# First expert's shares applied after its products, one root for two norms, and a new instruction order

### Which function is being tuned?

```python
def _layernorm(x, g, b):
    m = jnp.mean(x, axis=-1, keepdims=True)
    v = jnp.var(x, axis=-1, keepdims=True)
    return (x - m) * jax.lax.rsqrt(v + 1e-5) * g + b

def _moe(x, Wrouter, W1, W2):
    ...
    logits = xf @ Wrouter
    topk_w, topk_idx = jax.lax.top_k(logits, 2)
    topk_w = jax.nn.softmax(topk_w, axis=-1)
    we = jnp.zeros((N, E), x.dtype).at[jnp.arange(N)[:, None], topk_idx].add(topk_w)
    def body(acc, expert):
        W1e, W2e, we_e = expert
        h = jax.nn.gelu(xf @ W1e, approximate=False)
        return (acc + we_e[:, None] * (h @ W2e), None)
    ...

h = h + _L1_attn_ref(_layernorm(h), ...)
x = _layernorm(h)
x = x + _attention(_layernorm(x, ln1_g, ln1_b), Wqkv, Wproj)
x = x + _moe(_layernorm(x, ln2_g, ln2_b), Wrouter, W1, W2)
h = h + x
```

### What was edited?

1. The down products of the first expert (blocks 0 to 5) take the GELU outputs without the shares, are issued five blocks after their up products (FIRST = 5), and start banks 0 and 1. When they are complete, VectorE multiplies both banks by the first expert's shares (a copy of bank 6 in SBUF) into SBUF, and the residual and the other seven experts begin the banks anew. VectorE adds the first expert's part at the end, where ScalarE copied one half before.
2. The root of the second of the two norms is computed from the variance of the first norm's input, 1 / sqrt(v (1 + eps) + eps^2), in place of statistics of the first norm's output, and the second norm reads the first norm's input.
3. ORDER is replaced ahead of the experts, on all four engines. Only a part of its lines is shown.

```diff
...
-        oproj2.1 oturn2.2 weight2.3 oproj2.2 turn6.0 oturn2.3 keep_oproj2_2.1 oproj2.3 keep_oproj2_3.1 keep_oturn2_1.1
-        keep_oproj2_2.1 keep_oturn2_2.1 turn6.1 keep_oturn2_1.1 turn6.2 keep_oturn2_3.2 turn6.3 logits.0 logits.1
-        logits.2 logits.3 keep_turn6_2.1 keep_logits_1.1
...
+        oproj2.2 oproj2.3 keep_oturn2_2.1 keep_oturn2_1.1 keep_oproj2_3.2 keep_oproj2_1.1 turn6.0 turn6.1
+        keep_oproj2_2.1 turn6.2 keep_oturn2_0.1 keep_oturn2_3.1 keep_oturn2_2.1 turn6.3 logits.0 logits.1 logits.2
+        logits.3
...
     "vector": """
...
-        logits_out.3 gelu_set.0
...
+        gated.2 gated.3 round2.2 round2.3 proj1_out.0 hturn_out.2 hturn_out.3 erf1.0 turn3_out.2 turn3_out.3 high0.3
+        high1.0 erf1.1 proj1_out.1 erf1.2 oturn1_out.0 gelu_set.0 erf1.3 oturn1_out.1 oturn1_out.2 turn5_out.0
+        turn5_out.1 high1.1 oturn1_out.3 rready.0 high1.2 proj2_out.0 turn5_out.2 turn5_out.3 exp2.0 proj2_out.1
+        turn2_out.0 exp2.1 high1.3 turn2_out.1 high2.0 high2.1 exp2.2 oturn2_out.0 exp2.3 high2.2 oturn2_out.1
+        turn2_out.2 turn2_out.3 oturn2_out.2 oturn2_out.3 high6.0 high6.1 high6.2 high2.3 high6.3 logits_out.0
...
     "gpsimd": """
-        bias.0 low0.0 root1.0 bias.1 root1.1 root1.2 root2.0 root2.1 low0.1 root1.3 rstd3.0 rstd3.1 root2.2 low0.2
-        root2.3 keys1.0 rstd3.2 rstd3.3 keys1.1 low0.3 low1.0 rstd4.0 rstd5.0 rstd4.1 rstd5.1 rstd4.2 rstd5.2 rstd4.3
-        rstd5.3 clear.0 low1.1 low1.2 low1.3 low2.0 low2.1 low2.2 low2.3 hx.0 rstd6.0 rstd6.1 hx.1 hx.2 rstd6.2 hx.3
-        rstd6.3 second.0
+        bias.0 bias.1 low0.0 root1.0 low0.1 root1.1 root1.2 root2.0 root2.1 low0.2 root1.3 rstd3.0 rstd3.1 root2.2
+        root2.3 keys1.0 rstd3.2 rstd3.3 keys1.1 rstd5.0 rstd5.1 rstd4.0 rstd4.1 rstd5.2 rstd5.3 rstd4.2 rstd4.3 low0.3
+        low1.0 low1.1 low1.2 low1.3 low2.0 low2.1 rstd6.0 low2.2 rstd6.1 hx.0 rstd6.2 rstd6.3 low2.3 hx.1 hx.2
+        second.0 hx.3 clear.0
     """,
...
+        web0 = put(r, "web0", [128, N], F32)
+        firstA = put(r, "firstA", [128, N], F32)
+        firstB = put(r, "firstB", [K1, N], F32)
+        firstC = put(r, "firstC", [K1, N], F32)
...
+            def root_again(i):
+                pool.wait_ge(*after(L5, "mv", i))
+                nc.gpsimd.tensor_tensor(rstd5[:, i:i + 1], vare5[:, i:i + 1], halfneg[:, :], ALU.pow
+                                        ).then_inc(LN[i]["rstd"], 1)
...
                 pe.wait_ge(RT["hx"], i + 1)
                 if i == 0:
                     pe.wait_ge(RT["hxz"], 1)
-                    pe.wait_ge(RT["raw"], 1)
+                    pe.wait_ge(X["scaled"], 3)
                 for c in range(2):
                     nc.tensor.matmul(ps[:, c, cols(i)], hx[:, i, c * K0:(c + 1) * K0], ident[0:R, 0:R],
                                      start=(i == 0), stop=False)
...
             def down(j):
                 e, k = divmod(j, FM)
                 w2 = slots[e % SLOTS][2]
-                last = j == E * FM - 1
+                begin, last = j == 0, j == E * FM - 1
                 pe.wait_ge(X["gl"], j + 1)
+                if begin:
+                    pe.wait_ge(RT["raw"], 1)
                 high, low = gh[:, j % 3, :], gl[:, j % 3, :]
-                nc.tensor.matmul(ps[:, 1, 0:N], w2[:, k, K0:D + K1], high, start=False, stop=False)
-                mm = nc.tensor.matmul(ps[:, 1, 0:N], w2[:, k, K0:D + K1], low, start=False, stop=last)
+                nc.tensor.matmul(ps[:, 1, 0:N], w2[:, k, K0:D + K1], high, start=begin, stop=False)
+                mm = nc.tensor.matmul(ps[:, 1, 0:N], w2[:, k, K0:D + K1], low, start=False, stop=last or j == FM - 1)
                 if last:
                     mm.then_inc(X["ends"], 1)
 
-                nc.tensor.matmul(ps[:, 0, 0:N], w2[:, k, 0:K0], high, start=False, stop=False)
+                nc.tensor.matmul(ps[:, 0, 0:N], w2[:, k, 0:K0], high, start=begin, stop=False)
                 nc.tensor.matmul(ps[:, 0, 0:N], w2[:, k, D + K1:2 * D], high, start=False, stop=False)
-                mm = nc.tensor.matmul(ps[:, 0, 0:N], w2[:, k, 0:K0], low, start=False, stop=last)
+                mm = nc.tensor.matmul(ps[:, 0, 0:N], w2[:, k, 0:K0], low, start=False, stop=last or j == FM - 1)
                 mm.then_inc(X["down"], 1)
 
             def shares(e):
                 if e == 0:
                     pe.wait_ge(RT["weTl"], 1)
                     pe.wait_ge(RT["select"], 1)
-                else:
-                    pe.wait_ge(X["gate"], max(FM * (e - 1), 1))
+                elif e == 2:
+                    pe.wait_ge(X["first"], 1)
+                elif e > 2:
+                    pe.wait_ge(X["gate"], FM * (e - 2))
                 nc.tensor.matmul(ps[:, 6 + e % 2, 0:N], select[:, e, :], weT[:, :], start=True, stop=True
                                  ).then_inc(X["web"], 1)
 
             for j in range(E * FM + LAG):
                 if j < E * FM:
                     up(j)
-                if j == 4:
+                if j == FIRST + 1:
                     shares_turned()
+                if j == FIRST + 3:
+                    shares(0)
+                    shares(1)
+                if FIRST <= j < FIRST + FM:
+                    down(j - FIRST)
+                if j == LAG + FM - 1:
                     for i in range(T):
                         residual_turned(i)
-                if j == 6:
-                    shares(0)
-                if j >= LAG and (j - LAG) % FM == 3 and (j - LAG) // FM + 1 < E:
+                if j >= LAG + FM and (j - LAG) % FM == 3 and (j - LAG) // FM + 1 < E:
                     shares((j - LAG) // FM + 1)
-                if j >= LAG:
+                if j >= LAG + FM:
                     down(j - LAG)
 
         @block.scalar
...
                 nc.scalar.activation(graw[:, j % RING, :], ps[:, 2 + j % 4, 0:N], ACT.Gelu).then_inc(X["gelu"], 1)
 
             def high(j):
-                act.wait_ge(X["gate"], j + 1)
+                if j < FM:
+                    act.wait_ge(X["gelu"], j + 1)
+                else:
+                    act.wait_ge(X["gate"], j - FM + 1)
                 if j >= 3:
                     act.wait_ge(X["down"], j - 2)
                 nc.scalar.copy(gh[:, j % 3, :], graw[:, j % RING, :]).then_inc(X["gh"], 1)
                 act.wait_ge(RT["hxz"], 2)
                 nc.scalar.copy(weT[0:E, :], ps[0:E, 7, 0:N]).then_inc(RT["weTh"], 1)
 
+            def first_shares():
+                act.wait_ge(X["web"], 1)
+                nc.scalar.copy(web0[:, :], ps[:, 6, 0:N]).then_inc(X["first"], 1)
+
             for j in range(E * FM + LAG - 3):
                 e, m = divmod(j, FM)
                 if j < E * FM:
                     gelu(j)
-                if j == 3:
+                if j == FIRST + 1:
                     shares_out()
-                if j >= LAG - 3:
+                if j == FIRST + 4:
+                    first_shares()
+                if FIRST - 3 <= j < FIRST + FM - 3:
+                    high(j - FIRST + 3)
+                if j >= LAG + FM - 3:
                     high(j - LAG + 3)
                 if e >= 1 and 2 <= m <= 5 and e + 2 < E:
                     expert_high(e + 2, m - 2)
             act.wait_ge(X["ends"], 1)
             nc.scalar.copy(lowB[:, :], ps[K1:128, 1, 0:N]).then_inc(X["lowB"], 1)
-            act.wait_ge(X["down"], E * FM)
-            nc.scalar.copy(outA[:, :], ps[:, 0, 0:N]).then_inc(X["outA"], 1)
 
         @block.vector
         def _(dve):
...
                 dve.wait_ge(*after(L, "mv", i))
-                g, b = (0, 1) if L == L5 else (2, 3)
-                nc.vector.scalar_tensor_tensor(y[:, i, 0:D], x1[:, i, :], mv[:, i, 0:1], gains[:, g, :],
+                src, root, g, b = (h, rstd5, 0, 1) if L == L5 else (x1, rstd, 2, 3)
+                nc.vector.scalar_tensor_tensor(y[:, i, 0:D], src[:, i, :], mv[:, i, 0:1], gains[:, g, :],
                                                ALU.subtract, ALU.mult).then_inc(vector_own, own_v.one())
                 dve.wait_ge(vector_own, own_v.n)
                 dve.wait_ge(*after(L, "rstd", i))
-                nc.vector.scalar_tensor_tensor(y[:, i, 0:D], y[:, i, 0:D], rstd[:, i:i + 1], gains[:, b, :],
+                nc.vector.scalar_tensor_tensor(y[:, i, 0:D], y[:, i, 0:D], root[:, i:i + 1], gains[:, b, :],
                                                ALU.mult, ALU.add).then_inc(LN[i]["y"], 1)
...
                                         ).then_inc(A["res"], 1)
                 dve.wait_ge(A["res"], i + 1)
                 ln_stats(L, i, stream)
+                if L == L4:
+                    variance_again(i)
+
+            def variance_again(i):
+
+
+                dve.wait_ge(*after(L4, "mv", i))
+                nc.vector.tensor_scalar(vare5[:, i:i + 1], mv[:, i, 1:2], 1.0 + EPS_LN, EPS_LN * EPS_LN, ALU.mult, ALU.add
+                                        ).then_inc(LN[i]["mv"], 1)
 
             def second_stream(i):
-
```

(108 more changed lines are left out.)

9 lines of the change are left out of this document (removed).

### What does the profiler show before the change?

How to read it: one execution, slowest core, us unless ns; L and a number is a source line. 1 busy time by engine, 2 the same in 40 slices (tenths; PEclk the granted TensorE clock), 3 DMA queues, 4 the chain that set the end, 5 groups by cost and what they waited for, 6 DMA issues and landing times.

```text
span 229.9 us, 4682 instructions; the slowest of 8 cores (225.0 to 229.9 us)
## 1 busy us (share of the span) xinstructions
PE 213.8 (93%) x1770; PEld 193.2 (84%) x1770; DVE 158.3 (69%) x371; ACT 122.2 (53%) x267; POOL 102.3 (45%) x135
## 2 busy tenths in 40 slices
PE   8989899999974888899999999989999999999993
PEld 8869479679953676698898999879999999999993
DVE  0065462599899798636976546875499997996782
ACT  2001428616572556501946848325589788886562
POOL 8535100005217171207533099631089997992000
PEclk9999999999999799979999999997999999999999
DMA  6999999800000000001400006510001562300001
GB/s 130 272 262 333 152 317 196 347 5 4 0 1 1 3 0 0 4 0 62 180 0 0 3 0 241 199 46 0 1 3 24 216 240 93 149 6 0 0 3 40
DMA packets 6718, 20.30 MB, mean 88 GB/s; under 512 B 1343, under 2 KB 3151, under 8 KB 6376
## 3 DMA queue, kind: packets, MB, share of 16 engines
q1 hardware_dynamic: 5880, 18.58, 25.7%
q0 software_dynamic: 384, 0.84, 2.0%
q10 hardware_dynamic: 432, 0.59, 1.0%
HBM read 19.78 MB, written 0.23 MB: 87 GB/s over the span
## 4 chain that ended last, share of the span: by engine, by line
PE 73%; DVE 11%; issue 6%; ACT 4%; POOL 3%; DMA 3%; DVEq 0%; ACTq 0%; POOLq 0%
PE ps L791 14%; PE ps L513 6%; PE ps L514 5%; PE ps L659 4%; PE ps L517 3%; PE ps L518 3%; PE ps L800 3%; PE ps L720 3%; PE ps L801 3%; PE ps L807 3%; PE ps L805 3%; PE ps L806 3%; PE ps L492 3%; DMA xp<-in_x_dram 3%; PE ps L576 2%
## 5 line engine op out<-in xcount | busy, mean ns | idle before, releaser
L448 POOL TENSOR_TENSOR e1l<-est,e1h 128x768 fp32r<-128x768 f32 x16 | 30.5, 1924 | 39.2 <-ACT e1h L963 39.1
L1407 DVE TENSOR_TENSOR gl<-graw,gh 128x296 fp32r<-128x296 f32 x48 | 38.6, 805 | 5.0 <-ACT gh L1048 4.7
L791 PE MATMUL ps<-xT,e1h 128*128 128x296 f32 x144 | 35.4, 310 | 0.0
L791 PE MATMUL ps<-xT,e1l 128*128 128x296 f32 x96 | 28.3, 307 | 0.0
L1048 ACT CAST gh<-graw 128x296 fp32r<-128x296 f32 x48 | 21.1, 439 | 10.1 <-DVE graw L1400 5.6
L791 PEld LDWEIGHTS ps<-xT,e1h 128*128 128x128 f32 x144 | 25.7, 197 | 0.0
L513 PE MATMUL ps<-xf,w 128*128 128x148 f32 x108 | 23.8, 304 | 1.0 <-ACT xf L848 1.0
L1400 DVE TENSOR_TENSOR graw<-graw,ps 128x296 f32<-128x296 f32 x48 | 21.6, 453 | 4.4 <-PE ps L817 4.4
L1042 ACT ACTIVATE graw<-ps 128x296 f32<-128x296 f32 x48 | 19.9, 415 | 6.5 <-PE ps L791 6.0
L514 PE MATMUL ps<-xf,w 128*128 128x148 f32 x108 | 23.3, 299 | 0.0
L513 PEld LDWEIGHTS ps<-xf,w 128*128 128x128 f32 x108 | 18.0, 200 | 1.3 <-ACT xf L848 1.3
(11 more groups left out here) (200 smaller groups left out, 511.8 us busy)
## 6 DMA issues: line engine op xcount, KB each, us to landing
est<-in_moe_dram SPq DMA_DIRECT2D x8, 768.0 KB, 5.3
est<-in_moe_dram SPq DMA_DIRECT2D x8, 576.0 KB, 7.0
w<-in_w_dram SPq DMA_DIRECT2D x1, 1152.0 KB, 11.3
win_in<-in_win_dram SPq DMA_DIRECT2D x1, 1024.0 KB, 11.4
w<-in_w_dram SPq DMA_DIRECT2D x5, 192.0 KB, 7.8
xp<-in_x_dram SPq DMA_DIRECT2D x3, 296.0 KB, 6.0
wtok<-in_wtok_dram ACTq DMA_DIRECT2D x3, 192.0 KB, 7.1
wo<-in_wo_dram SPq DMA_DIRECT2D x1, 576.0 KB, 17.7
```

Source lines behind the costliest of these rows:

```text
L448: nc.gpsimd.tensor_tensor(e1l[:, c, :], raw, e1h[:, c, :].bitcast(F32), ALU.subtract).then_inc(W["el"], 1)
L791: mm = nc.tensor.matmul(ps[:, 2 + j % 4, 0:N], wt, xT[:, k, :], start=(n == 0), stop=(n == 4))
L1407: nc.vector.tensor_tensor(gl[:, j % 3, :], graw[:, j % RING, :], gh[:, j % 3, :].bitcast(F32), ALU.subtract).then_inc(X["gl"], 1)
```

### What were the times without the change?

| | |
|---|---|
| time, median of 3 runs | 232.53 us (232.24 to 233.66) |
| profiled execution, its own time | 231.74 us |
| its span, slowest core (all: 225.0 to 229.9) | 229.9 us |
| PE busy | 213.8 us (93%) |
| DVE busy | 158.3 us (69%) |
| ACT busy | 122.2 us (53%) |
| POOL busy | 102.3 us (45%) |
| gate products, DVE L1400 | 48, mean 453 ns |
| low parts, DVE L1407 | 48, mean 805 ns |
| GELU, ACT L1042 | 48, mean 415 ns |
| high parts, ACT L1048 | 48, mean 439 ns |

### Faster or slower?

Faster: a run takes 2.5% less time than it did.

The changed kernel takes 227.15 us (median of 5 runs, 226.15 to 227.57) against 232.53 us for the kernel before, taken beside it: ratio 0.975, 95% interval 0.970 to 0.980 (the quotient of the two medians, 0.977, lies inside it). The profiled execution has a span of 224.9 us on its slowest core (all cores: 221.2 to 224.9).

The account below looks back on a forecast made before the run. The prediction took TensorE to bound the kernel in the expert stage, where the change acts most. Its terms, 0 - 1.1 - 0.7 - 0.3 + 0.4 = -1.7 us, led from 232.5 to 230.8 us, range 228.3 to 233.3.

Parts of the forecast that it names:

- the other rearrangements ahead of the experts: Ahead of the experts: the new order's remaining moves, taken as minus 0.3 us with an uncertainty of 2 us.
- The second norm's root: Ahead of the last norm: this root no longer waits for the first norm applied and measured again; perhaps minus 0.7 us.
- The residual sums ahead of the last norm's roots: 148 to 152 us: two GpSimd sums, 0.59 and 0.56 us, stand before the roots; roots first gives minus 1.1 us.
- the slow stretches: 96 to 100 us ran at granted clock 0.73; whether the new order has as long a slow stretch was left open.
- The experts, 0 us: Expert stage: TensorE is always busy and keeps every matmul, so 0 us, at most some tenths if first shares are late.
- the end, plus 0.4 us: After the last product: three VectorE additions in a row replace a ScalarE copy and one add; about 0.4 us more.
- VectorE's 2.7 us less of share products: Expert stage: six share products of 453 ns leave VectorE, four scaling operations come; little slack gained.
- a late ScalarE table load: Before a long matmul run: 1 us wait plus 2 us slow clock gives 234 us; slower by over 1%: 0.11.

### Why was the prediction right in direction and wrong in size?

The kernel got 5.4 us faster, ratio 0.975 (0.970 to 0.980). Forecast was 1.7 us faster, 230.8 us with a range of 228.3 to 233.3, and 227.15 us lies below that range.

**The main cause.** The gain is the new order ahead of the experts; in the second attention the order needs the one root for two norms beside it. The new code (expert stage and one root) under the old order took 232.62 us (ratio 1.001); the new order and the one root with the old expert stage took 227.62 us (ratio 0.979). The larger part of it is one GpSimd operation. Before, the 1.80 us remainder of the first expert's weights ran from 71.03 to 72.83 us, and VectorE, for which TensorE then waited, stood in an operation on 74 values for 2.07 us in place of 0.15. With that operation and the ScalarE step that feeds it moved to an earlier place, and nothing else changed, the kernel took 229.60 us against 232.79 (ratio 0.986, 0.982 to 0.991), and TensorE's wait behind the stand fell from 2.60 to 0.68 us. The first attention and the feed-forward fell from 65.47 us at best, and 66.9 us in the median of the cores, to 63.55 us on all of them; the 1.92 us at full clock are the stand, and the rest of the median is a clock that stayed up. Of the changed kernel's 2.5%, this run's gain is 1.4%.

**The step that failed: "the other rearrangements ahead of the experts I take as minus 0.3 us".** The prediction gave this term 2 us either way. It is worth 3.1 us in the first attention and feed-forward alone (median 66.9 to 63.8 us; at full clock 1.6 us, 65.47 to 63.83). The trace of before held the term: the chain of waits had 1.96 us of "issue" right after the start of an operation on 74 values, and GpSimd's timeline had the remainder beside it. The prediction has no reading of that stretch. VectorE was busy there for 3.79 to 3.86 us of every 4 from 64 to 76 us, and a reading by busy share would have taken this for work.

**The second norm's root, minus 0.7 us.** Mis-sized. That stretch (first scores of the second attention to those of the third) fell from 30.41 to 28.72 us at full clock, and from 31.25 to 28.73 in the median. The one root alone, under the old order, left it at 30.55 us. It pays only with the new sequence of TensorE, and that sequence needs it: with the old norms put back under the new order the kernel took 238.20 us, and TensorE waited 1.97 and 3.50 us for norm outputs (1.55 us of the second is a further stand of VectorE beside a weight remainder). Three smaller parts of the 1.7 us at full clock can be read from the traces and were not tested by themselves. Two matmuls moved across the border of the stretch, 0.2 us. Eight of ten spare matmuls went; the time in which TensorE ran nothing else fell from 0.64 to 0.27 us. And the new order puts a projection ahead of the first weighting, where TensorE of the kernel before (here core 6) stood for the attention weights:

```profile
93.94 1.74 PE L659 MATMUL ps<-V,Pt 74*74 74x68 f32 x24 [0.73 <-DVE Pt L1296]
```

**The residual sums ahead of the last norm's roots, minus 1.1 us: 0.1 us at most.** The third attention and the last norm took 29.78 us and take 29.85; with the same work in both it is 27.64 and 27.50. The chain of waits named the sum as part of the path, but the root behind it had barely been held up. The timeline of GpSimd of the kernel before, at the last tile, and then that of VectorE:

```profile
150.26 0.58 POOL L466 TENSOR_TENSOR hx<-h,x 74x192 f32<-74x192 f32 x1
150.83 0.28 POOL L400 TENSOR_TENSOR vare<-mv,eps_ln 74x1 f32<-74x1 f32 x1
```

```profile
150.57 0.18 DVE L1081 BATCH_NORM_AGGREGATE mv<-stats 74x2 f32<-74x6 f32 x1
```

The variance was ready at 150.75 us and the root's first operation began at 150.83: removing the sum could give 0.08 us. A chain shows what released a step last, not how much earlier the next cause would have. The sum of this term and the one before it, minus 1.8 us, came near the 1.6 us that the two stretches lost together at full clock (60.19 to 58.57 us). That is luck: the larger term was nearly nothing, and the smaller one twice its size.

**The clock.** The prediction left open whether the slow stretches would stay. Of the kernel before, five of eight cores lost 1.35 to 2.45 us to it in the first attention and feed-forward, against the 65.47 us of the others, and four lost 1.7 us in the second attention (on core 1, granted clock 0.74 and 0.83 from 72 to 80 us and 0.73 from 96 to 100; TensorE had been busy for only 2.81 and 2.32 us of 4 from 64 to 72, and for 3.05 of 4 from 92 to 96). In the profiled execution of the changed kernel no core lost any there, nor with the two steps moved alone. But the new order of the first stretch with the old rest still had a slow clock in the second attention on four cores, and the kernel with only the expert stage put back, whose order there is that of the changed kernel, lost 1.1 to 1.2 us to it in the first stretch on four. Median minus lowest core before is 1.4 us in the first stretch and 0.8 us in the second: about 2.2 of the 5.4 us is a clock that fell less often in these executions. No run here holds it apart from the order.

**The experts, 0 us, and the end, plus 0.4 us: right.** TensorE was full in the experts before and after (15.00 of 15 us in both), from first up to last down product 70.54 and 70.58 us (lowest core 69.49 and 69.09). The last addition ends 0.91 us behind the last matmul in place of 0.51. The step from logits to experts got 0.45 us shorter, as four spare matmuls went there. VectorE's 2.7 us less of share products bought at most 0.4 us there. It had more slack than the prediction read from 7.62 us of 8: the low parts took 805 ns in the mean but 464 ns where GpSimd was idle, so some 16 us of VectorE's 158 busy us (48 times the difference, an estimate) were standing.

**The rival that was feared, a late ScalarE table load, did not come.** In both kernels ScalarE loads the table for the first GELU right behind the last copy of the logits, for 1.28 us (from 151.80 us on core 6 before, from 150.74 us on core 5 after).

### What carries over to other kernels?

Before "VectorE is busy here" goes into a sum, look for operations that last far longer than others of their form, and at what GpSimd does at that moment; a chain of waits with a long "issue" behind a tiny operation is the same sign. Where VectorE bounds a stretch, put long GpSimd work beside VectorE operations that read PSUM or one SBUF tensor. A shorter path of dependences was worth something only with a sequence that uses it, so test code and order apart, in both directions.

### What did the runs show of the hardware?

VectorE operations with two tensors in SBUF stood while GpSimd took the remainder of a weight tensor, itself from two tensors in SBUF: 2.07 us in place of 0.15 beside a remainder of 1.80 us, and 5.09 us in place of 0.41 beside four such operations in a row. It is no slowdown in proportion to the size, since 74 values were held for as long as 128x296 (at most 1.74 us in the rows below).

Not every GpSimd operation holds VectorE. With the two steps moved, the same operation on 74 values took 0.16 us at 72.37 us, inside a GpSimd root on 74 values that began at 72.12 us and took 0.55. In the kernel before such a root ran too when the stand began (70.51 to 71.06 us), and the remainder's recorded start, 71.03 us, is 0.27 us behind the start of the stand. That the stand is gone with the remainder moved shows that the remainder is its cause; why it caught an operation that began before it is open.

Operations with an operand in PSUM were not held: the 48 gate products of the kernel before lasted 447 to 464 ns, with GpSimd busy beside many of them.

The remainders gl of the kernel before, both operands in SBUF, first at the end of the experts, where GpSimd is idle, and then from 170 to 190 us, where it works (count, shortest, median and longest in ns):

```profile
L1407 DVE TENSOR_TENSOR gl<-graw,gh x13: 457/464/470, 212.8 to 224.8; 128x296 fp32r<-128x296 f32 x13
```

```profile
L1407 DVE TENSOR_TENSOR gl<-graw,gh x15: 482/905/1741, 169.8 to 188.8; 128x296 fp32r<-128x296 f32 x15
```

The Trainium skill, page "SBUF — State Buffer", section "SBUF: two separate sides", says that VectorE and GpSimd share a pair of ports under an exclusive lock, held for a whole instruction, and that a VectorE operation with two SBUF inputs contends for it with a GpSimd operation that reads SBUF. The traces here agree for the weight remainders, with 2.07 us for 0.15, and differ in two points. The root on 74 values reads SBUF as well and held nothing. And a stand can last longer than one instruction: in the case of 5.09 us GpSimd got through four operations in a row (127.61 to 132.80 us) while VectorE, asking since 127.92 us, got no turn between them. In the experts of the kernel before it did get its turn: a low part that began at 175.84 us, inside the first of two remainders in a row (175.24 to 179.25 us), ended at 177.54 us, 1.7 us ahead of the second. What decides between the two isn't shown.
